# Scaling the sums instead of x, and a deeper ring of raw tiles, in a residual layer norm over A @ (x * W)

## The chip, the cores and the metric

One core of one Trainium2 chip. The metric is device microseconds of the kernel, the median of three runs. What can be told apart from no change here is about 1%.

## What is computed

```python
# x: 8192 x 128, adj: 8192 x 8192, W: 128, all float32
hidden = x * W
y = x + adj @ hidden
out = (y - mean(y, -1)) / sqrt(var(y, -1) + 1e-5)
```

adj is nearly all zeros, but is stored and read dense: 268 MB, against 4 MB for x and 4 MB for the output.

## The kernel before, in words

The host lays adj out as 256 tiles of 1 MB. A tile belongs to one of 16 groups (512 rows of the output) and one of 16 parts (512 rows of x); in SBUF it is 128 partitions by 4 chunks by 512 columns (`raw`). Groups run one after the other, and within a group the parts k = 0 to 15.

To keep float32 precision, each operand is split in a high half (a copy rounded to fp32r) and a low half (what the rounding left), and three products are summed: high by high, low of x by high of adj, high of x by low of adj. A tile takes this way:

- SyncE (SP) loads it into one of RING = 4 raw slots (L139). From the fifth tile on it first waits until VectorE has finished with the tile that held the slot (`lo_made`).
- ScalarE (ACT) makes `a_hi` (L188). It waits for the load, and for TensorE to have used the split slot (also 4).
- VectorE (DVE) makes `a_lo` = raw - a_hi (L236). This frees the raw slot.
- TensorE (PE) runs 12 matmuls of 512 columns into the group's PSUM bank: 8 that need `a_hi` alone (L337 with `h_hi`, L339 with `h_lo`), then 4 that need `a_lo` (L343).

In group 0 each tile also needs its part of hidden = x * W: SP loads the part into `x_sb` (L152), VectorE multiplies by W (L297, function `hidden`), ScalarE copies the high half (L203), GpSimd (POOL) subtracts for the low half (L225). x itself stays in SBUF for the residual.

When a group is done, its sums are transposed and normalised while the next group runs: ScalarE copies PSUM to `yT` after the third tile of the next group (L192, COPY_AFTER = 2), TensorE turns it in four 128x128 transposes (L352), VectorE adds x (L243), takes batch-norm statistics of four blocks (L247, L253), combines them in seven small operations, ScalarE takes the root (L196), VectorE refines the reciprocal and writes four normalised blocks (L288), SP stores them (L143). Groups 1 to 14 are a loop on each engine (`Fori`); group 0 and the last group are written out. In the last group, loads, splits and products go by single chunks.

Of the kernel before, what the change touches and what calls it, by code (L numbers as in the profile page):

```python
# [5 lines left out]
F32 = mybir.dt.float32  # L30
# [11 lines left out]
TURN_AFTER = 2
STATS_AFTER = 4
ROOT_AFTER = 6
NORM_AFTER = 7
STORE_AFTER = 15  # L50

def resnorm_program(nc, x, adj, w, ident, out):

    _, NC, F = x.shape
    TILES = adj.shape[0]
    TPG = NC // CHUNKS
    GROUPS = TILES // TPG
    BLOCKS = ROWS // P
    LAPS = TPG // RING  # L60
    assert F == P and TPG % RING == 0 and GROUPS * ROWS == NC * P

    def steps(g, k):

        if isinstance(g, int) and g == GROUPS - 1:
            return [(slice(c, c + 1), g * TPG + k * CHUNKS + c + 1) for c in range(CHUNKS)]
        return [(slice(0, CHUNKS), g * TPG + (k + 1))]

    def made_after(g, k):

        return steps(g, k)[-1][1] if k >= 0 else g * TPG + (k + 1)

    def is_fine(chunks):
        return chunks.stop - chunks.start < CHUNKS

    with ExitStack() as ctx:
# [6 lines left out]
        x_sb = sb("x_sb", [P, NC, F])  # L83
        h_hi = sb("h_hi", [P, NC, F], F32R)
        h_lo = sb("h_lo", [P, NC, F], F32R)
        h_full = sb("h_full", [P, 2, CHUNKS, F])
        w_sb = sb("w_sb", [P, F])
        ident_sb = sb("ident_sb", [P, P])
        raw = sb("raw", [P, RING, CHUNKS, ROWS])
        a_hi = sb("a_hi", [P, RING, CHUNKS, ROWS], F32R)  # L90
        a_lo = sb("a_lo", [P, RING, CHUNKS, ROWS], F32R)
        yT = sb("yT", [P, ROWS])
        z = sb("z", [P, BLOCKS, F])
        stats = sb("stats", [P, BLOCKS, 6])
# [18 lines left out]
        h_hi_made = sem("h_hi_made")
        h_lo_made = sem("h_lo_made")
# [16 lines left out]
        @block.sync  # L131
        def _(sp):
            def load(g, k):
                slot = k % RING
                for chunks, _ in steps(g, k):
                    signal = tile_loaded[slot]
                    if is_fine(chunks):
                        signal = chunk_loaded[slot][chunks.start]
                    sp.dma_start(raw[:, slot, chunks], adj[g * TPG + k, :, chunks]).then_inc(signal, 16)  # L139

            def store(g, b0=0, b1=BLOCKS):
                sp.wait_ge(rows_made, g * BLOCKS + b1)
                sp.dma_start(out[g, :, b0:b1], o_sb[:, b0:b1]).then_inc(consts_then_rows, 16)  # L143

            for k in range(TPG):
                cs = slice(k * CHUNKS, (k + 1) * CHUNKS)
                if k >= 2:  # L150
                    sp.wait_ge(h_made, k - 1)
                sp.dma_start(x_sb[:, cs], x[:, cs]).then_inc(x_loaded[k % 2], 16)  # L152
                if k == 0:
                    sp.dma_start(w_sb[:, :], w[:, :].to_broadcast([P, F])).then_inc(consts_then_rows, 16)
                    sp.dma_start(ident_sb[:, :], ident).then_inc(consts_then_rows, 16)
                if k >= RING:
                    sp.wait_ge(lo_made, k - RING + 1)
                load(0, k)

            def later_group(g):  # L160
                for k in range(TPG):
                    sp.wait_ge(lo_made, made_after(g, k - RING))
                    load(g, k)
                    if k == STORE_AFTER:
                        store(g - 1)

            with sp.Fori(1, GROUPS - 1) as g:
                later_group(g)
            later_group(GROUPS - 1)
            store(GROUPS - 1, 0, BLOCKS // 2)  # L170
            store(GROUPS - 1, BLOCKS // 2, BLOCKS)
            sp.wait_ge(consts_then_rows, CONSTS + 16 * (GROUPS + 1))

        @block.scalar
        def _(act):
            def split_tile(g, k):

                slot = k % RING
                if not (isinstance(g, int) and g == 0 and k < RING):
                    act.wait_ge(tile_used, g * TPG + (k - RING + 1))  # L180
                for chunks, _ in steps(g, k):
                    if is_fine(chunks):

                        act.wait_ge(chunk_loaded[slot][chunks.start], 16 * (k // RING + 1))
                    else:

                        act.wait_ge(tile_loaded[slot], (g * LAPS + (k // RING + 1)) * 16)
                    act.activation(a_hi[:, slot, chunks], raw[:, slot, chunks], ACT.Copy).then_inc(hi_made, 1)  # L188

            def copy_sums(g, bank):  # L190
                act.wait_ge(tile_used, (g + 1) * TPG)
                act.activation(yT[:, :], sums[:, bank], ACT.Copy).then_inc(sums_copied, 1)  # L192
# [7 lines left out]
            for k in range(TPG):  # L200
                cs = slice(k * CHUNKS, (k + 1) * CHUNKS)
                act.wait_ge(h_made, k + 1)
                act.activation(h_hi[:, cs], h_full[:, k % 2], ACT.Copy).then_inc(h_hi_made, 1)  # L203
                split_tile(0, k)

            def later_group(g):
                for k in range(TPG):
                    split_tile(g, k)
                    if k == COPY_AFTER:
                        copy_sums(g - 1, (g - 1) % 2)  # L210
                    if k == ROOT_AFTER:
                        take_root(g - 1)

            with act.Fori(1, GROUPS - 1) as g:
                later_group(g)
            later_group(GROUPS - 1)
            copy_sums(GROUPS - 1, (GROUPS - 1) % 2)
            take_root(GROUPS - 1)

        @block.gpsimd  # L220
        def _(pool):
            for k in range(TPG):
                cs = slice(k * CHUNKS, (k + 1) * CHUNKS)
                pool.wait_ge(h_hi_made, k + 1)
                pool.tensor_tensor(h_lo[:, cs], h_full[:, k % 2], h_hi[:, cs].bitcast(F32),  # L225
                                   ALU.subtract).then_inc(h_lo_made, 1)

        @block.vector
        def _(vec):
            def split_tile(g, k):  # L230
                slot = k % RING

                for chunks, made in steps(g, k):
                    vec.wait_ge(hi_made, made)
                    vec.tensor_tensor(a_lo[:, slot, chunks], raw[:, slot, chunks],  # L236
                                      a_hi[:, slot, chunks].bitcast(F32), ALU.subtract).then_inc(lo_made, 1)

            def residual(g):

                done = g * VEC_STEPS
                vec.wait_ge(sums_turned, g + 1)
                vec.tensor_tensor(z[:, :, :], turned[:, :, :], x_sb[:, bass.ds(g * BLOCKS, BLOCKS)],  # L243
                                  ALU.add).then_inc(vec_step, 1)
                vec.wait_ge(vec_step, done + 1)
                for b in range(BLOCKS // 2):
                    vec.bn_stats(stats[:, b], z[:, b]).then_inc(vec_step, 1)  # L247
# [43 lines left out]
            def hidden(k):  # L291
# [3 lines left out]
                if k >= 2:  # L295
                    vec.wait_ge(h_lo_made, k - 1)
# [99 lines left out]
```

## Time and profile before

| | us |
|---|---|
| median of 3 runs | 786.59 |
| lowest, highest run | 783.86, 790.01 |
| span of the profiled execution | 787.3 |
| TensorE busy in the span | 744.0 |
| VectorE busy | 670.2 |
| ScalarE busy | 519.4 |
| GpSimd busy | 40.8 |

The span runs from the first to the last instruction of the profiled execution. No time of that execution beside its span is given, so the span stands for it; it lies 0.7 us above the median of the runs. Matmuls are pipelined and their ends are modelled, so that TensorE's busy time says little: matmul starts are read instead. The mean granted TensorE clock was 0.998.

### The profile page before, as it was taken

How to read it: one execution, taken by the hardware profiler on the slowest of the kernel's cores; microseconds unless marked ns; L12 is line 12 of the kernel's file. 1: busy time of each engine (PE TensorE's matmuls, PEld its weight loads, DVE VectorE, ACT ScalarE, POOL GpSimd, SP SyncE). 2: the span in 40 equal slices, each digit the busy share in tenths (PEclk: the TensorE clock that was granted, in tenths of full speed). 3: DMA queues.
4: the chain of work that ended last, by engine and by line, in shares of the span. 5: the costliest groups of instructions: out<-in, count | busy, mean ns of one | idle time of the engine just before them, and what ended most of it. 6: DMA issues, size and time to landing. Idle time of an engine off the chain costs nothing.

```text
span 787.3 us, 9414 instructions
## 1 busy us (share of the span) xinstructions
PE 744.0 (95%) x3136; PEld 572.2 (73%) x3136; DVE 670.2 (85%) x640; ACT 519.4 (66%) x354; POOL 40.8 (5%) x20
## 2 busy tenths in 40 slices
PE   4889999999999999999999999999999999999996
PEld 3556777777887777777777877777777777777784
DVE  5998978989897897978879897897978878888996
ACT  5666666666766666666666666766666666666884
POOL 4663000000000000000000000000000000000000
PEclk9999999999999999999999999999999999999999
DMA  8999999999999999999999999999999999999993
GB/s 341 343 326 348 347 375 349 349 381 352 411 371 349 372 340 377 349 362 343 351 363 359 364 349 364 359 355 362 351 378 350 332 376 339 375 345 338 368 383 131
DMA packets 48824, 277.08 MB, mean 352 GB/s; under 512 B 5424, under 2 KB 5936, under 8 KB 18096
## 3 DMA queue, kind: packets, MB, share of 16 engines
q1 hardware_dynamic: 48816, 276.98, 94.8%
q8 instruction: 4, 0.07, 0.0%
q14 instruction: 4, 0.03, 0.0%
HBM read 272.76 MB, written 4.19 MB: 352 GB/s over the span
## 4 chain that ended last, share of the span: by engine, by line
DMA 43%; DVE 28%; ACT 12%; issue 9%; PE 6%; SPq 1%; DVEq 0%; ACTq 0%
DMA raw<-adj_l 43%; DVE a_lo L236 22%; ACT a_hi L188 12%; PE sums L343 2%; DVE h_full L297 2%; PE sums L337 2%; PE sums L339 2%; DVE z L243 1%; DVE stats L253 1%; DVE stats L247 0%; SPq L139 0%; DVE gap L257 0%; DVE o_sb L288 0%; DVE gap L262 0%; DVE newton L278 0%
## 5 line engine op out<-in xcount | busy, mean ns | idle before, releaser
L236 DVE TENSOR_TENSOR a_lo<-raw,a_hi 128x2048 fp32r<-128x2048 f32 (+1 forms) x304 | 588.0, 1954 | 98.8 <-ACT a_hi L188 96.7
L188 ACT ACTIVATE a_hi<-raw 128x2048 fp32r<-128x2048 f32 (+1 forms) x304 | 499.1, 1647 | 209.8 <-DMA raw<-adj_l 192.7
L337 PE MATMUL sums<-a_hi,h_hi 128*128 128x512 f32 x1024 | 405.7, 396 | 13.7 <-ACT a_hi L188 13.4
L339 PE MATMUL sums<-a_hi,h_lo 128*128 128x512 f32 x1024 | 400.3, 391 | 0.0
L343 PE MATMUL sums<-a_lo,h_hi 128*128 128x512 f32 x1024 | 295.3, 402 | 22.0 <-DVE a_lo L236 21.1
L343 PEld LDWEIGHTS sums<-a_lo,h_hi 128*128 128x128 f32 x1024 | 183.3, 188 | 97.5 <-DVE a_lo L236 64.2
L337 PEld LDWEIGHTS sums<-a_hi,h_hi 128*128 128x128 f32 x1024 | 192.7, 188 | 67.9 <-ACT a_hi L188 11.5
L339 PEld LDWEIGHTS sums<-a_hi,h_lo 128*128 128x128 f32 x1024 | 192.9, 188 | 39.6
L225 POOL TENSOR_TENSOR h_lo<-h_full,h_hi 128x512 fp32r<-128x512 f32 x16 | 40.6, 2538 | 26.9 <-ACT h_hi L203 26.9
L297 DVE TENSOR_TENSOR h_full<-x_sb,w_sb 128x512 f32<-128x512 f32 x16 | 26.2, 1639 | 8.0 <-DMA ident_sb<-ident_l 5.5
L203 ACT ACTIVATE h_hi<-h_full 128x512 fp32r<-128x512 f32 x16 | 10.1, 631 | 23.9 <-DVE h_full L297 23.9
L196 ACT ACTIVATE root<-var 128x4 f32<-128x4 f32 x16 | 3.3, 204 | 26.0 <-DVE var L266 26.0
L288 DVE TENSOR_SCALAR o_sb<-z,mean,rstd 128x128 f32<-128x128 f32 x64 | 17.8, 341 | 0.0
L243 DVE TENSOR_TENSOR z<-turned,x_sb 128x512 f32<-128x512 f32 x16 | 10.9, 683 | 4.0 <-PE turned L352 4.0
L192 ACT ACTIVATE yT<-sums 128x512 f32 (+1 forms) x16 | 9.2, 577 | 3.4 <-PE sums L343 3.4
L352 PE MATMUL turned<-ident_sb,yT 128*128 128x128 f32 x64 | 9.6, 272 | 0.7 <-ACT yT L192 0.7
L352 PEld LDWEIGHTS turned<-ident_sb,yT 128*128 128x128 f32 x64 | 7.9, 139 | 3.1 <-ACT yT L192 1.1
L247 DVE BATCH_NORM_STATS2 stats<-z 128x6 f32<-128x128 f32 x32 | 7.8, 285 | 0.6
L253 DVE BATCH_NORM_STATS2 stats<-z 128x6 f32<-128x128 f32 x32 | 7.7, 282 | 0.0
L261 DVE TENSOR_SCALAR mean<-mean 128x4 f32<-128x4 f32 x16 | 2.7, 170 | 0.6
L256 DVE TENSOR_TENSOR mean<-stats 128x4 f32<-128x4 f32 x16 | 2.7, 166 | 0.6
L280 DVE SCALAR_TENSOR_TENSOR rstd<-newton,rstd 128x4 f32<-128x4 f32 x16 | 2.6, 163 | 0.5
(14 smaller groups left out, 22.6 us busy)
## 6 DMA issues: line engine op xcount, KB each, us to landing
raw<-adj_l SPq DMA_DIRECT2D x240, 1024.0 KB, 7.1
raw<-adj_l SPq DMA_DIRECT2D x64, 256.0 KB, 6.9
x_sb<-x_l SPq DMA_DIRECT2D x16, 256.0 KB, 4.7
out_l<-o_sb SPq DMA_DIRECT2D x15, 256.0 KB, 7.6
out_l<-o_sb SPq DMA_DIRECT2D x2, 128.0 KB, 1.7
w_sb<-w_l SPq DMA_DIRECT2D x1, 64.0 KB, 3.1
ident_sb<-ident_l SPq DMA_DIRECT2D x1, 64.0 KB, 3.8
```

What stands on the lines that cost most here:

```text
L188: act.activation(a_hi[:, slot, chunks], raw[:, slot, chunks], ACT.Copy).then_inc(hi_made, 1)
L203: act.activation(h_hi[:, cs], h_full[:, k % 2], ACT.Copy).then_inc(h_hi_made, 1)
L225: pool.tensor_tensor(h_lo[:, cs], h_full[:, k % 2], h_hi[:, cs].bitcast(F32), ALU.subtract).then_inc(h_lo_made, 1)
L236: vec.tensor_tensor(a_lo[:, slot, chunks], raw[:, slot, chunks], a_hi[:, slot, chunks].bitcast(F32), ALU.subtract).then_inc(lo_made, 1)
L243: vec.tensor_tensor(z[:, :, :], turned[:, :, :], x_sb[:, bass.ds(g * BLOCKS, BLOCKS)], ALU.add).then_inc(vec_step, 1)
L253: vec.bn_stats(stats[:, b], z[:, b]).then_inc(vec_step, 1)
L288: vec.tensor_scalar(o_sb[:, b], z[:, b], mean[:, b:b + 1], rstd[:, b:b + 1], ALU.subtract, ALU.mult).then_inc(rows_made, 1)
L297: vec.tensor_tensor(h_full[:, k % 2], x_sb[:, cs], w_sb[:, :].unsqueeze(1).to_broadcast([P, CHUNKS, F]), ALU.mult).then_inc(h_made, 1)
L337: pe.matmul(sums[:, bank], h_hi[:, k * CHUNKS + c], a_hi[:, slot, c], start=(k == 0 and c == 0), stop=False)
L339: pe.matmul(sums[:, bank], h_lo[:, k * CHUNKS + c], a_hi[:, slot, c], start=False, stop=False)
L343: mm = pe.matmul(sums[:, bank], h_hi[:, k * CHUNKS + c], a_lo[:, slot, c], start=False, stop=(k == TPG - 1 and c == CHUNKS - 1))
L352: t = pe.transpose(turned[:, b], yT[:, b * P:(b + 1) * P], ident_sb[:, :])
```

## The change

- `x` is split directly (`x_hi`, `x_lo`); nothing is multiplied by W at the start. W is applied as a scale per partition when ScalarE copies the sums to `yT` (L199). x is not kept: the residual is `x_hi + x_lo` (L266, `xr`).
- The low half of x is made by VectorE (L253). GpSimd has no work left.
- 8 raw slots (RAW) beside 4 slots of each half (SPLIT). x parts come through 4 work slots, which later hold `yT`, `z`, `xr` and `o_sb`.
- Tiles 0 to 63 take groups 0 to 3 in turn for each part of x, so 4 tiles use one part before the next is needed. Groups 4 to 15 follow one by one. Six PSUM banks hold the sums, two the transposed ones. The normalisation of a group starts at its `bases` tile, at least APART = 10 tiles after the one before.
- The first tile and the first part of x are loaded and split by chunks; the last group goes by whole tiles.
- Statistics are combined by `bn_aggr` (L281). Rows are centred and scaled by ScalarE (L210, L214) in place of VectorE, except half of the last group's. The copy of the sums stands after the second tile that follows the group, and the transposes on TensorE after the first.
- All loops are written out.

```diff
-RING = 4
+RAW = 8
+SPLIT = 4
+BANKS = 6
+TOGETHER = 4
+XIN = 4
...
+def tile_order(groups, per_group):
+    first = [(g, k) for k in range(per_group) for g in range(TOGETHER)]
+    return first + [(g, k) for g in range(TOGETHER, groups) for k in range(per_group)]
...
+            for c in range(CHUNKS):
+                sp.dma_start(work[:, 0, c], x[0, :, c]).then_inc(x_chunk_loaded[c], 16)
+                sp.dma_start(raw[:, 0, c], adj[0, :, c]).then_inc(chunk_loaded[c], 16)
+            for t in range(1, TILES):
+                if t >= RAW:
+                    sp.wait_ge(lo_made, split_of(t - RAW))
+                sp.dma_start(raw[:, t % RAW], adj[t]).then_inc(tile_loaded[t % RAW], 16)
...
+                if g == TOGETHER // 2 and t < TOGETHER * PARTS and k + 1 < PARTS:
+                    load_part(k + 1)
...
+            def split_tile(t):
+                act.wait_ge(tile_loaded[t % RAW], raw_lap(t))
+                if t >= SPLIT:
+                    act.wait_ge(tile_used, t - SPLIT + 1)
+                act.activation(a_hi[:, t % SPLIT], raw[:, t % RAW], ACT.Copy).then_inc(hi_made, 1)
...
+            def copy_sums(g):
+                act.wait_ge(tile_used, max(t for t, (h, _) in enumerate(order) if h == g) + 1)
+                if g >= 1:
+                    act.wait_ge(sums_turned, g)
+                act.activation(yT, sums[:, g % BANKS], ACT.Copy, scale=w_col).then_inc(sums_copied, 1)
...
+                for b in range(b0, b1):
+                    act.activation(o_sb[:, b], z[:, b], ACT.Identity, bias=moments[:, b, 0:1],
+                                   scale=-1.0).then_inc(rows_centred, 1)
+                for b in range(b0, b1):
+                    act.wait_ge(rows_centred, g * BLOCKS + b - b0 + 1)
+                    act.activation(o_sb[:, b], o_sb[:, b], ACT.Copy,
+                                   scale=nrstd[:, b:b + 1]).then_inc(rows_made, 1)
...
+            def split_part(k):
+                vec.wait_ge(x_hi_made, part_of(k))
+                cs = slice(k * CHUNKS, (k + 1) * CHUNKS)
+                vec.tensor_tensor(x_lo[:, cs], work[:, k % XIN], x_hi[:, cs].bitcast(F32),
+                                  ALU.subtract).then_inc(x_lo_made, 1)
...
+            def residual(g):
+                if g >= 1:
+                    vec.wait_ge(z_made, 2 * g)
+                cs = slice(g * BLOCKS, (g + 1) * BLOCKS)
+                vec.tensor_tensor(xr, x_hi[:, cs].bitcast(F32), x_lo[:, cs].bitcast(F32),
+                                  ALU.add).then_inc(residual_made, 1)
...
+            def variance(g):
+                for b in range(BLOCKS):
+                    vec.wait_ge(stats_made, g * BLOCKS + b + 1)
+                    vec.bn_aggr(moments[:, b], stats[:, b]).then_inc(moments_made, 1)
+                vec.wait_ge(moments_made, (g + 1) * BLOCKS)
+                vec.tensor_scalar(var[:, :], moments[:, :, 1], EPS, None, ALU.add).then_inc(var_made, 1)
...
-            def hidden(k):
-                cs = slice(k * CHUNKS, (k + 1) * CHUNKS)
-                vec.wait_ge(x_loaded[k % 2], 16 * (k // 2 + 1))
-                if k >= 2:
-                    vec.wait_ge(h_lo_made, k - 1)
-                vec.tensor_tensor(h_full[:, k % 2], x_sb[:, cs],
-                                  w_sb[:, :].unsqueeze(1).to_broadcast([P, CHUNKS, F]),
-                                  ALU.mult).then_inc(h_made, 1)
```

SyncE at the start of the program, before: `x_sb` is x, `raw` the ring of adj tiles; in brackets the semaphores that an instruction waits for.

```order
L152 DMA x_sb<-x_l 128x512
L154 DMA w_sb<-w_l 128x128
L155 DMA ident_sb<-ident_l 128x128
L139 DMA raw<-adj_l 128x2048
L152 DMA x_sb<-x_l 128x512
L139 DMA raw<-adj_l 128x2048
L152 DMA x_sb<-x_l 128x512 [waits h_made]
L139 DMA raw<-adj_l 128x2048
```

The same place now, from the last two chunk loads of the first tile on; `work` holds the parts of x.

```order
L159 DMA work<-x_l 128x128
L160 DMA raw<-adj_l 128x512
L164 DMA raw<-adj_l 128x2048 x2
L152 DMA work<-x_l 128x512
L164 DMA raw<-adj_l 128x2048 x4
L152 DMA work<-x_l 128x512
L164 DMA raw<-adj_l 128x2048
L164 DMA raw<-adj_l 128x2048 [waits lo_made]
L166 DMA consts_sb<-consts_l 128x129
```

Before, a part of x went out with every tile, the third of them after a wait. Now tiles 1 to 7 and two parts go out with no wait, and a part of x stands after every fourth tile.

VectorE in the first tiles, before: `h_full` is x * W, `a_lo` the low half of a tile.

```order
L297 TENSOR_TENSOR h_full<-x_sb,w_sb 128x512 [waits x_loaded1]
L236 TENSOR_TENSOR a_lo<-raw,a_hi 128x2048 [waits hi_made]
L297 TENSOR_TENSOR h_full<-x_sb,w_sb 128x512 [waits h_lo_made,x_loaded0]
L236 TENSOR_TENSOR a_lo<-raw,a_hi 128x2048 [waits hi_made]
L297 TENSOR_TENSOR h_full<-x_sb,w_sb 128x512 [waits h_lo_made,x_loaded1]
```

The same place now, from the last chunk of the first tile on.

```order
L300 TENSOR_TENSOR x_lo<-work,x_hi 128x128 [waits x_hi_made]
L303 TENSOR_TENSOR a_lo<-raw,a_hi 128x512 [waits hi_made]
L258 TENSOR_TENSOR a_lo<-raw,a_hi 128x2048 [waits hi_made] x3
L253 TENSOR_TENSOR x_lo<-work,x_hi 128x512 [waits x_hi_made]
L258 TENSOR_TENSOR a_lo<-raw,a_hi 128x2048 [waits hi_made] x4
```

The product with W between each two tiles is gone, and a subtraction of the same shape stands between each four.

ScalarE after a group's last tile, before (group 0 and the three tiles that follow, and the root further on): `yT` is the copy of the sums.

```order
L188 ACTIVATE a_hi<-raw 128x2048 [waits tile_loaded2,tile_used]
L192 ISA [waits tile_used]
L192 ACTIVATE yT<-sums 128x512
L188 ACTIVATE a_hi<-raw 128x2048 [waits tile_loaded3,tile_used]
L180 REGISTER_ALU
```

The same place now (groups 1 and 2); `work` is `yT` in L199 and the output rows in L210 and L214.

```order
L193 ACTIVATE a_hi<-raw 128x2048 x7
L203 ACTIVATE root<-var 128x4
L193 ACTIVATE a_hi<-raw 128x2048 x3
L199 ACTIVATE work<-sums,consts_sb 128x512
L210 ACTIVATE work<-work,moments 128x128 x4
L214 ACTIVATE work<-work,nrstd 128x128 x4
```

The copy moved one tile nearer to the group's end, and eight activations of 128x128 are new on ScalarE.

## Rows read from the trace of the kernel before

**Rows 1.** The page: span, and busy time of each engine.

```profile
span 787.3 us, 9414 instructions
PE 744.0 (95%) x3136; PEld 572.2 (73%) x3136; DVE 670.2 (85%) x640; ACT 519.4 (66%) x354; POOL 40.8 (5%) x20
```

**Rows 2.** Chain that ended last: start us, length us, work.

```profile
2.12 5.83 DMA raw<-adj_l
...
384.52 7.53 DMA raw<-adj_l
392.13 1.93 ACT a_hi L188
394.08 2.30 DVE a_lo L236
396.55 7.64 DMA raw<-adj_l
...
484.39 8.65 DMA raw<-adj_l
...
497.48 6.87 DMA raw<-adj_l
```

**Rows 3.** Groups by line and form: busy us, mean ns, idle before, releasers.

```profile
L188 ACT ACTIVATE a_hi<-raw 128x2048 fp32r<-128x2048 f32 x240 | 459.8, 1918 | 205.6 <-DMA raw<-adj_l 190.6 <-PE sums L343 14.4
...
L243 DVE TENSOR_TENSOR z<-turned,x_sb 128x512 f32<-128x512 f32 x16 | 10.9, 683 | 4.0 <-PE turned L352 4.0
...
L192 ACT ACTIVATE yT<-sums 128x512 f32 x14 | 8.1, 575 | 0.0
...
L253 DVE BATCH_NORM_STATS2 stats<-z 128x6 f32<-128x128 f32 x32 | 7.7, 282 | 0.0
```

**Rows 4.** The page's DMA queues: packets, MB, share of 16 engines.

```profile
q1 hardware_dynamic: 48816, 276.98, 94.8%
q8 instruction: 4, 0.07, 0.0%
```

**Rows 5.** Timeline of ScalarE, 481.9 to 505 us: start, length, idle before.

```profile
493.06 1.92 ACT L188 ACTIVATE a_hi<-raw 128x2048 fp32r<-128x2048 f32 x1 [1.18 <-DMA raw<-adj_l]
495.58 1.92 ACT L188 ACTIVATE a_hi<-raw 128x2048 fp32r<-128x2048 f32 x1 [0.60 <-DMA raw<-adj_l]
...
501.29 1.92 ACT L188 ACTIVATE a_hi<-raw 128x2048 fp32r<-128x2048 f32 x1 [0.85 <-DMA raw<-adj_l]
504.37 1.92 ACT L188 ACTIVATE a_hi<-raw 128x2048 fp32r<-128x2048 f32 x1 [1.16 <-DMA raw<-adj_l]
```

**Rows 6.** Stretches: busy PE, PEld, DVE, ACT, POOL; clock, DMA share, GB/s.

```profile
536.00:543.00 7.00, 6.82 (x29) 4.97 (x29) 5.25 (x3) 3.99 (x4) 0.00 (x0) 1.00 1.02 423
...
80.00:760.00 680.00, 662.68 (x2817) 514.07 (x2816) 580.41 (x559) 454.44 (x290) 0.00 (x0) 1.00 0.97 359
```

**Rows 7.** Timeline of TensorE: 482 to 488 us, and a group's transposes.

```profile
482.26 1.07 PE L343 MATMUL sums<-a_lo,h_hi 128*128 128x512 f32 x4
...
487.70 1.07 PE L343 MATMUL sums<-a_lo,h_hi 128*128 128x512 f32 x4
...
502.95 1.07 PE L343 MATMUL sums<-a_lo,h_hi 128*128 128x512 f32 x4
...
504.21 0.48 PE L337 MATMUL sums<-a_hi,h_hi 128*128 128x512 f32 x1
```

**Rows 8.** Timeline of VectorE in group 0.

```profile
21.63 2.28 DVE L236 TENSOR_TENSOR a_lo<-raw,a_hi 128x2048 fp32r<-128x2048 f32 x1
...
25.53 2.28 DVE L236 TENSOR_TENSOR a_lo<-raw,a_hi 128x2048 fp32r<-128x2048 f32 x1
```

**Rows 9.** Timeline of SyncE's queue, the first issues.

```profile
0.75 0.38 SPq L152 DMA_DIRECT2D x_sb<-x_l  x1
...
3.07 0.43 SPq L139 DMA_DIRECT2D raw<-adj_l  x1
```

**Rows 10.** The last group's end: ScalarE's copy after the last product.

```profile
779.11 0.60 ACT L192 ACTIVATE yT<-sums 128x512 f32<-128x512 f32 x1 [3.41 <-PE sums L343]
```

More of the change, by code:

```diff
@@ L37, with norm_bases, resnorm_program, at @@
 CHUNKS = 4
-RING = 4
+RAW = 8
[3 more added lines that the diff above has]
+XIN = 4
 EPS = 1e-5
+TURN_AFTER = 1
 COPY_AFTER = 2
[L46 to L55, printed above, removed]
+RESIDUAL_AFTER = 2
+STATS_AFTER = 5
+VAR_AFTER = 7
+FACTOR_AFTER = 9
+NORM_AFTER = 12
+STORE_AFTER = 22
+APART = 10
+def tile_order(groups, per_group):
+    first = [(g, k) for k in range(per_group) for g in range(TOGETHER)]
+    return first + [(g, k) for g in range(TOGETHER, groups) for k in range(per_group)]
+def norm_bases(order, groups):
+    bases = []
+    for g in range(groups):
+        base = max(t for t, (h, _) in enumerate(order) if h == g) + 1
+        if bases and g < groups - 1:
+            base = max(base, bases[-1] + APART)
+        bases.append(base)
+    return bases
+def resnorm_program(nc, x, adj, consts, out):
+    PARTS, _, _, F = x.shape
     TILES = adj.shape[0]
-    TPG = NC // CHUNKS
-    GROUPS = TILES // TPG
+    GROUPS = TILES // PARTS
     BLOCKS = ROWS // P
[L60 to L74, printed above, removed]
+    LAST = GROUPS - 1
+    assert F == P and GROUPS * ROWS == PARTS * CHUNKS * P
+    order = tile_order(GROUPS, PARTS)
+    bases = norm_bases(order, GROUPS)
+    after = {(base - 1): g for g, base in enumerate(bases)}
+    def at(t, offset):
+        g = after.get(t - offset)
+        return None if g == LAST else g
+    def new_part(t):
+        g, k = order[t]
+        return k if g == 0 else None
+    def split_of(t):
+        return t + CHUNKS
+    def part_of(k):
+        return k + CHUNKS
     with ExitStack() as ctx:
@@ L132, in _ @@
         def _(sp):
[L133 to L143, printed above, removed]
@@ L148, in _ @@
-            for k in range(TPG):
-                cs = slice(k * CHUNKS, (k + 1) * CHUNKS)
-                if k >= 2:
[L151 to L172, printed above, removed]
+            def load_part(k):
+                if k >= XIN:
+                    sp.wait_ge(x_lo_made, part_of(k - XIN))
+                sp.dma_start(work[:, k % XIN], x[k]).then_inc(x_loaded[k % XIN], 16)
@@ L175, in _ @@
         def _(act):
[L176 to L188, printed above, removed]
@@ L228, in _ @@
+            act.wait_ge(tile_used, TILES)
+            for half in range(2):
+                cols = slice(half * ROWS // 2, (half + 1) * ROWS // 2)
+                act.activation(yT[:, cols], sums[:, LAST % BANKS, cols], ACT.Copy,
+                               scale=w_col).then_inc(sums_copied, 1)
+            take_root(LAST)
+            norm_rows(LAST, BLOCKS // 2, BLOCKS)
         @block.vector
         def _(vec):
[L230 to L237, printed above, removed]
@@ new lines, in products @@
+            def products(t):
+                g, k = order[t]
+                bank, slot = g % BANKS, t % SPLIT
+                if k == 0 and g >= BANKS:
+                    pe.wait_ge(sums_copied, g - BANKS + 1)
+                if new_part(t) is not None:
+                    pe.wait_ge(x_lo_made, part_of(k))
+                pe.wait_ge(hi_made, split_of(t))
+                for c in range(CHUNKS):
+                    pe.matmul(sums[:, bank], x_hi[:, k * CHUNKS + c], a_hi[:, slot, c],
+                              start=(k == 0 and c == 0), stop=False)
+                    pe.matmul(sums[:, bank], x_lo[:, k * CHUNKS + c], a_hi[:, slot, c],
+                              start=False, stop=False)
+                pe.wait_ge(lo_made, split_of(t))
+                for c in range(CHUNKS):
+                    mm = pe.matmul(sums[:, bank], x_hi[:, k * CHUNKS + c], a_lo[:, slot, c],
+                                   start=False, stop=(k == PARTS - 1 and c == CHUNKS - 1))
```

331 lines of the change are left out of this document (181 added, 150 removed).

## The prediction

> **What bounds the kernel now.** I read the page first: TensorE is busy 95% of a span of 787.3 us [rows 1]. That looks like the bound, but overlapping matmuls make it say little, so I looked for TensorE's own pace. Where all its inputs are there, two tiles take 487.70 - 482.26 = 5.44 us [rows 7], so 2.72 us a tile; 256 tiles at that pace are 696 us. The span is 91 us longer, so something else holds it back.
>
> Next the chain of waits. In the loop it repeats one piece: a load in flight, ScalarE's split 1.93 us, VectorE's split 2.30 us, and at once the next load, which could not be issued before [rows 2]. From 384.52 to 396.55 us that is 12.0 us for one turn of a ring of 4 slots, so 3.0 us a tile. The loop is bound by the ring: 7.5 us in flight plus 4.5 us of splitting, over 4. ScalarE's line agrees: 190.6 us of its idle time was ended by loads [rows 3].
>
> Does the load fly long because the DMA engines are full, or because loads are issued late? This decides the case. Over 80 to 760 us the engines are busy 0.97 of the time and move 359 GB/s [rows 6], which looks full. But from 536 to 543 us the share is 1.02 and the rate 423 GB/s [rows 6]. So a busy engine is not always an engine at its best: packet time stretches. ScalarE's timeline tells when. The load issued at 484.39 took 8.65 us [rows 2], so it stood behind others, and its tile is split at 493.06; the next starts at 495.58, 2.52 us later [rows 5]. The load issued at 497.48, after less lead, took 6.87 us [rows 2] and its tile came 3.08 us after the one before (501.29 to 504.37) [rows 5]. A load with others ahead of it follows them at 2.5 us; one issued when the queue is nearly dry comes late. I take it that the stretching is mostly the start-up of a queue that has run dry.
>
> Last, group 0. There VectorE is never idle, and its tiles lie 25.53 - 21.63 = 3.90 us apart [rows 8], since a product with W stands between them. Sixteen such tiles cost 16 x (3.90 - 2.72) = 19 us over TensorE's pace.
>
> **The change part by part.**
>
> *Eight raw slots.* A slot still needs about 4.5 us of splitting, but the other seven can be loaded meanwhile: seven tiles at 2.5 us are 17 us of work on the queue, well over the start-up and the splitting together. The queue stays fed, and the loads come at 2.5 us a tile, under TensorE's 2.72. The bound from below is 276.98 MB [rows 4] at 423 GB/s = 655 us. If every packet kept the time it has now and only idle DMA time went, it would be 0.948 x 787.3 = 746 us [rows 1, 4]. I take the fast end, because it is what loads with a lead show, and keep 746 for a rival.
>
> A rule speaks against this. The Trainium skill ("DMA: Bandwidth & Descriptors", Specifications) gives about 358 GB/s as what HBM lends one core, and says that for loads the HBM side binds; by that the loads alone are 277 / 358 = 774 us, an estimate. The 423 GB/s of [rows 6] disagrees, and the Trainium skill ("HBM Reference", Specifications) has a core that streams alone at about 425. The trace agrees with the second.
>
> *First groups in turn, W moved to the sums.* Over the first 64 tiles VectorE now needs four splits and one 128x512 subtraction (683 ns by the like form, [rows 3]) for four tiles: 4 x 2.28 + 0.68 = 9.8 us, against TensorE's 10.9. The loads for four tiles and one part are 4 x 2.5 + 0.6 = 10.6 us. Both are below TensorE, the loads narrowly. The 19 us go. SyncE's waits for parts of x lie behind tiles that it has loaded 8 ahead, so nothing queues behind them. W costs nothing: it is a scale on a copy that exists.
>
> *Start.* SyncE issues 0.46 us apart (0.75 to 3.07 for five steps) [rows 9], so the eight chunk loads are out by 4.0 us and tile 1 at 4.4. With some 3 us to land, the first tile is there at 7.0, tile 1 at 9.5, tile 2 at 12.0, a part of x, tile 3 at 15.1. Its splits take 1.93 + 2.30 and its last four products 0.9, so TensorE ends tile 3 at 20.2. Tiles 1 and 2 end at 14.6 and 17.4, so that from here TensorE's own pace is the later one.
>
> *Normalising a group.* On VectorE the sum for one group is one addition of 683 ns, two half additions (400 ns each, an estimate from the same row), four statistics of 282 ns, and nine small ones; these I take at 160 to 282 ns, the lower end from 4-column work that is shorter than the statistics. That is 4.1 to 5.1 us a group, and with 16 splits of 2.2 to 2.3 us about 41 us, under TensorE's 43.5. Groups 0 to 6 are normalised 10 tiles apart: 10 x 2.28 + 4.6 = 27.4 against 27.2, level; the four split slots carry it. The row writes go to ScalarE: eight activations of 128x128, at most 575 ns each [rows 3], 4.6 us; ScalarE has 16 x (2.72 - 1.92) = 12.8 us free per group. GpSimd's work ends, and nobody waits for it any more.
>
> *The copy of the sums* waits one tile earlier than before. When TensorE sets the pace, ScalarE has split the second tile after the group while TensorE still has two tiles of the group to do, so it stands idle about 2 x 2.72 - 1.93 = 3.5 us. Behind the copy are queued the splits of the third and fourth tile. After the copy (0.58 us) the third tile's halves are there at 0.58 + 1.93 + 2.30 = 4.8 us; TensorE needs the low half of it two tiles and eight products later, 2 x 2.72 + 1.81 = 7.3 us after the group's end. Covered by 2.5 us, so it costs nothing.
>
> *Transposes* stay on TensorE's path, since TensorE is now the bound: 504.21 - 502.95 = 1.26 us in place of the 0.91 of four products [rows 7], 0.35 us for each of 15 groups = 5.2 us.
>
> *End.* From the last product to the end it is now 787.3 - 779.1 = 8.2 us [rows 10]; the new end does as many steps on half tiles. I keep 8.2, within 1.5.
>
> **Sum.** 20.2 + 252 x 2.72 (685.4) + 5.2 + 8.2 = 719.0. I add 5 us for tiles that come late in the first 64, where the loads have 0.1 us a tile to spare. 724 us, 63 below the span. The span is 0.7 us above the median of the runs, so I compare directly: 724 against 786.6, 8% faster.
>
> **The rivals.**
>
> *The DMA engines stay slow.* Packets keep their stretched time: 746 us, plus 3 at the start and 10 after the last load, 759 us. For it: the share of 0.97 [rows 6] leaves little idle time to win. Against: 423 GB/s at the same share [rows 6].
>
> *The loads run at 359 GB/s whatever is queued.* 276.98 / 359 = 772, plus the same 13, 785 us: no change. Against it stands the same stretch of 423. The rule of about 358 GB/s that the Trainium skill states (see above) would have it so.
>
> *Splitting cannot follow.* ScalarE's idle 3.5 us at each copy, or its eight row writes, is not covered by four split slots: 15 x 2 to 15 x 3.5 us on top of 724, 754 to 776 us. For it: ScalarE and VectorE are left only four split slots although the raw ring is eight deep. Against: the 2.5 us of cover.
>
> *Written-out code starves TensorE.* This is the slow side. Four fetches of 0.07 MB in all [rows 4] served code for 48 written-out tiles; 256 tiles need some five times that, about 0.4 MB or 24 fetches. If each holds TensorE for the 7.5 us that a load flies, that is 180 us on 724, 904 us; slower than before from 62 / 24 = 2.6 us a fetch. Against: group 0 is written out today too, and its tiles go at VectorE's pace of 3.90 us [rows 8], with no slower one among those shown.
>
> **How the numbers follow.** I give 0.72 to the forecast, whose own range is 713 (no tile late, a short end) to 740 (every tile 0.06 us late); 0.12 to slow DMA engines, 0.06 to the splitting; 0.05 to no gain; 0.05 to the code fetches and to any other loss. A measurement of this kernel tells about 1% from no change. So faster 0.90, same 0.05, slower 0.05. The range of 8 in 10 takes the forecast's own and most of the next two: 713 to 759.
>
> **What would show it.** Right: TensorE's tiles 2.72 to 2.75 us apart from tile 4 to the end, its idle time near nothing after 20 us; ScalarE's waits for loads gone from 190 us to under 20, and in their place waits for TensorE; the flight of a load longer, 12 to 20 us, at an unchanged or higher rate near 390 GB/s; SyncE waiting for slots. Group 0's 3.9 us spacing gone. Wrong: ScalarE still waits mostly for loads (DMA engines slow), TensorE waits for `a_hi` after each group's end (splitting), or TensorE has gaps that no semaphore ends (code).

## Result and profile after

| | before | after |
|---|---|---|
| median, us | 785.23 (4 runs, 778.57 to 790.01) | 746.81 (4 runs, 746.18 to 747.34) |
| span of the profiled execution, us | 787.3 | 744.4 |

The ratio is 0.950, with an interval of 0.9435 to 0.9562: 5.0% faster. The forecast was 724 us, 8% faster; the time lies inside the range, 22.8 us above the point.

The page of the kernel after: busy time of each engine, DMA queues (packets, MB, share), and the chain that ended last by engine; it answers to [rows 1, 4].

```profile
span 744.4 us, 7909 instructions
PE 729.1 (98%) x3136; PEld 584.4 (79%) x3136; DVE 633.4 (85%) x537; ACT 544.0 (73%) x437; POOL 0.2 (0%) x4
q1 hardware_dynamic: 42624, 276.91, 94.1%
q8 instruction: 24, 0.39, 0.2%
PE 97%; DMA 1%; ACT 0%; SPq 0%; DVE 0%; issue 0%; ACTq 0%; DVEq 0%
```

Before, the chain went round the ring of loads and splits [rows 2]; now 97% of it is TensorE. The waits of the kernel after (who, for whom: total us, times, longest) answer to the idle times in [rows 3]:

```profile
ACT a_hi L193 <- PE sums L368: 125.7, 148, 1.3
ACT work L199 <- PE sums L368: 29.0, 8, 3.7
ACT a_hi L193 <- DMA raw<-adj_l: 25.0, 29, 1.9
PE sums L362 <- ACT a_hi L193: 2.1, 1, 2.1
```

ScalarE waited 190.6 us for loads [rows 3]; now it waits 25.0 us for them and 125.7 us for TensorE. TensorE waits for a high half once in the tile loop, 2.1 us in tile 1. So it sets the end from then on, and its pace is the thing to read. The same point of four tiles in a row, from TensorE's timeline (start, length, operation):

```profile
20.80 1.09 PE L368 MATMUL sums<-a_lo,x_hi 128*128 128x512 f32 x4
...
23.60 1.09 PE L368 MATMUL sums<-a_lo,x_hi 128*128 128x512 f32 x4
24.53 0.40 PE L362 MATMUL sums<-a_hi,x_hi 128*128 128x512 f32 x1
...
26.40 1.09 PE L368 MATMUL sums<-a_lo,x_hi 128*128 128x512 f32 x4
...
186.00 1.09 PE L368 MATMUL sums<-a_lo,x_hi 128*128 128x512 f32 x4
186.93 0.60 PE L377 MATMUL turned<-consts_sb,work 128*128 128x128 f32 x4
187.28 0.48 PE L362 MATMUL sums<-a_hi,x_hi 128*128 128x512 f32 x1
...
189.22 1.09 PE L368 MATMUL sums<-a_lo,x_hi 128*128 128x512 f32 x4
```

A tile takes 23.60 - 20.80 = 2.80 us with nothing waited for, where the same 12 products took 2.72 before [rows 7]. With a group's transposes it takes 189.22 - 186.00 = 3.22, so 0.42 more; the mean of the 15 groups is 0.427.

The forecast's sum can now be set against the span, term by term:

| term | forecast | after |
|---|---|---|
| TensorE begins tile 4 | 20.2 | 24.53 |
| 252 tiles | 252 x 2.72 = 685.4 | 252 x 2.80 = 705.6 |
| 15 turns of a group | 5.2 | 15 x 0.427 = 6.4 |
| from the last product to the end | 8.2 | 7.9 |
| added for late tiles | 5 | 0 |
| sum | 724.0 | 744.4 |

The pace is 20.2 of the 20.4 us. The rest cancels. Of the 22.8 us between forecast and median, the other 2.4 lie outside this sum: the profiled execution took 746.18 us, 1.8 more than its span, which the forecast took for the time, and the median lies 0.6 above that execution.

### The profile page after: what moved, and what is told of

The parts are those of the page before. It is cut to its first block, busy times and chain, and to the rows that moved or that the text cites. A ratio compares the mean times of both kernels' runs of the same rounds, so it can differ in the third digit from the quotient of the medians.

```text
span 744.4 us, 7909 instructions
## 1 busy us (share of the span) xinstructions
PE 729.1 (98%) x3136; PEld 584.4 (79%) x3136; DVE 633.4 (85%) x537; ACT 544.0 (73%) x437; POOL 0.2 (0%) x4
## 4 chain that ended last, share of the span: by engine, by line
PE 97%; DMA 1%; ACT 0%; SPq 0%; DVE 0%; issue 0%; ACTq 0%; DVEq 0%
PE sums L364 32%; PE sums L362 32%; PE sums L368 32%; DMA raw<-adj_l 1%; PE turned L377 1%; ACT a_hi L193 0%; SPq L160 0%; SPq L159 0%; DVE stats L276 0%; DVE work L271 0%; ACT work L210 0%; ACT work L243 0%; PE turned L399 0%; ACTq L79 0%; ACT work L214 0%
## 5 line engine op out<-in xcount | busy, mean ns | idle before, releaser
L258 DVE TENSOR_TENSOR a_lo<-raw,a_hi 128x2048 fp32r<-128x2048 f32 x255 | 576.7, 2287 | 90.8 <-ACT a_hi L193 90.1
L193 ACT ACTIVATE a_hi<-raw 128x2048 fp32r<-128x2048 f32 x255 | 485.3, 1917 | 151.2 <-PE sums L368 125.7
L362 PE MATMUL sums<-a_hi,x_hi 128*128 128x512 f32 x1020 | 404.4, 396 | 2.1 <-ACT a_hi L193 2.1
L364 PE MATMUL sums<-a_hi,x_lo 128*128 128x512 f32 x1020 | 404.5, 397 | 0.0
L368 PE MATMUL sums<-a_lo,x_hi 128*128 128x512 f32 x1020 | 279.1, 395 | 0.0
L362 PEld LDWEIGHTS sums<-a_hi,x_hi 128*128 128x128 f32 x1020 | 191.7, 188 | 48.5 <-ACT a_hi L193 2.7
L364 PEld LDWEIGHTS sums<-a_hi,x_lo 128*128 128x128 f32 x1020 | 191.9, 188 | 46.6
L368 PEld LDWEIGHTS sums<-a_lo,x_hi 128*128 128x128 f32 x1020 | 191.4, 188 | 47.0
L199 ACT ACTIVATE work<-sums,consts_sb 128x512 f32<-128x512 f32 x15 | 10.2, 680 | 29.0 <-PE sums L368 29.0
L210 ACT ACTIVATE work<-work,moments 128x128 f32<-128x128 f32 x62 | 19.7, 391 | 0.8 <-DVE nrstd L295 0.8
L214 ACT ACTIVATE work<-work,nrstd 128x128 f32<-128x128 f32 x62 | 19.8, 392 | 0.0
L266 DVE TENSOR_TENSOR work<-x_hi,x_lo 128x512 f32<-128x512 f32 x16 | 10.9, 684 | 0.0
L253 DVE TENSOR_TENSOR x_lo<-work,x_hi 128x512 fp32r<-128x512 f32 x15 | 10.3, 684 | 0.0
L383 PE MATMUL sums<-a_hi,x_hi 128*128 128x512 f32 x4 | 3.0, 747 | 6.2 <-ACT a_hi L222 6.2
L383 PEld LDWEIGHTS sums<-a_hi,x_hi 128*128 128x128 f32 x4 | 1.2, 298 | 7.4 <-ACT a_hi L222 7.3
```

Source lines behind the costliest of these rows:

```text
L193: act.activation(a_hi[:, t % SPLIT], raw[:, t % RAW], ACT.Copy).then_inc(hi_made, 1)
L210: act.activation(o_sb[:, b], z[:, b], ACT.Identity, bias=moments[:, b, 0:1], scale=-1.0).then_inc(rows_centred, 1)
L214: act.activation(o_sb[:, b], o_sb[:, b], ACT.Copy, scale=nrstd[:, b:b + 1]).then_inc(rows_made, 1)
L253: vec.tensor_tensor(x_lo[:, cs], work[:, k % XIN], x_hi[:, cs].bitcast(F32), ALU.subtract).then_inc(x_lo_made, 1)
L258: vec.tensor_tensor(a_lo[:, t % SPLIT], raw[:, t % RAW], a_hi[:, t % SPLIT].bitcast(F32), ALU.subtract).then_inc(lo_made, 1)
L266: vec.tensor_tensor(xr, x_hi[:, cs].bitcast(F32), x_lo[:, cs].bitcast(F32), ALU.add).then_inc(residual_made, 1)
```

## The experiments

### What slows a matmul from 226.7 to 233.3 ns

The first theory was that this place sets the pace; its rivals were the written-out code, other work beside TensorE, and the DMA engines running fuller.

`e1_moved_32` adds 32 bytes behind `consts_sb` (distance 64 modulo 256):

```diff
         consts_sb = sb("consts_sb", [P, P + 1])
+        sb("gap_to_64", [P, 8])
```

> The changed kernel with 32 unused bytes per partition behind the 516-byte constants tile, so that raw, a_hi and a_lo start at a multiple of 64 bytes (before they started 32 bytes past one; in the kernel before the change they started at one). Theory A, the place of TensorE's moving operand costs 7 ns a matmul: tiles 2.72 us apart in place of 2.80, span 744.4 - 256 x 0.08 = 724 us, about 0.92 of the kernel before. Rival B, the 0.08 us come from the written-out code, the six PSUM banks or the faster loads: 2.80 us a tile and 744 to 747 us as it is.

`e6_moved_2048` puts `consts_sb` elsewhere (distance 0):

```diff
+        sb("gap_to_2048", [P, 480])
         x_hi = sb("x_hi", [P, PARTS * CHUNKS, F], F32R)
         x_lo = sb("x_lo", [P, PARTS * CHUNKS, F], F32R)
-        consts_sb = sb("consts_sb", [P, P + 1])
...
         work = sb("work", [P, XIN, CHUNKS, F])
+        consts_sb = sb("consts_sb", [P, P + 1])
```

> The changed kernel with the constants tile moved behind the others and a gap in front, so that x_hi, x_lo, raw, a_hi and a_lo all start at a multiple of 2048 bytes. Theory A with 64 bytes as all that counts: the same as the run with 32 bytes moved, 2.72 us a tile, 724 us. Theory A2, a coarser boundary counts too and is part of the 2.72: tiles under 2.72 us, at the least 12 x 512 columns at 2.4 GHz = 2.56 us, and then loads at 2.5 us and VectorE at 2.3 to 2.6 us share the bound, 685 to 715 us. Rival B: 744 to 747 us.

TensorE's timeline in `e1_moved_32`, then in `e6_moved_2048`:

```profile
300.71 1.08 PE L369 MATMUL sums<-a_lo,x_hi 128*128 128x512 f32 x4
...
303.46 1.08 PE L369 MATMUL sums<-a_lo,x_hi 128*128 128x512 f32 x4
```

```profile
302.01 1.07 PE L369 MATMUL sums<-a_lo,x_hi 128*128 128x512 f32 x4
...
304.73 1.07 PE L369 MATMUL sums<-a_lo,x_hi 128*128 128x512 f32 x4
```

2.75 us a tile, and 2.72. So at 64 bytes the pace is neither of the two that were expected, and no layout brought less than 2.72 (theory A2). The times follow: `e1_moved_32` 734.04 us, ratio 0.934 (0.9293 to 0.9381); `e6_moved_2048` 727.7 us, ratio 0.925 (0.9207 to 0.9294). Nothing but addresses was changed, so the rivals that go by code or by load fall: at 160 to 180 us `e6_moved_2048` loads at 427 GB/s, not below the 422 of the kernel after.

`e2_before_moved_32` does the reverse, 32 bytes into the kernel before:

```diff
+        sb("gap_of_32", [P, 8])
         raw = sb("raw", [P, RING, CHUNKS, ROWS])
```

> The kernel before with 32 unused bytes in front of raw, so that raw, a_hi and a_lo start 32 bytes past a 128-byte boundary there too. Theory A: where TensorE is not kept waiting (the last group) matmuls lie 0.2333 us apart in place of 0.2267, the group 64 x 3 x 0.0067 = 1.3 us longer; in the loop the ring still bounds, so the whole is 0 to 5 us slower, 786 to 791 us. Rival B, the place costs nothing and the written-out code or the banks do: 0.2267 us and no change.

Its timeline in the last group, where no input is late:

```profile
777.23 0.39 PE L338 MATMUL sums<-a_hi,h_hi 128*128 128x512 f32 x1
...
779.32 0.40 PE L338 MATMUL sums<-a_hi,h_hi 128*128 128x512 f32 x1
```

Nine matmuls in 2.09 us are 232 ns each: the old kernel slows as the new one did. Its time is 790.93 us, ratio 1.0027 (0.9994 to 1.006), no change, since the ring and not TensorE bounded it. So in the kernel before either place gave the same time, and the time could not show what the place is worth.

The next two ask which place counts. `e7_moved_96` lets `a_hi` start at a multiple of 128 while the distance is 128:

```diff
         consts_sb = sb("consts_sb", [P, P + 1])
+        sb("gap_to_128", [P, 24])
```

> The changed kernel with 96 unused bytes behind the constants tile: raw, a_hi and a_lo start at a multiple of 128 bytes, the weights where they were. So far 32 bytes past a 128-byte boundary gave 2.80 us a tile, 64 bytes past one 2.747, 2048-byte starts 2.720. Theory A128, a start at a multiple of 128 bytes is what the moving operand needs: 2.72 us a tile, 727 us like the run at 2048 bytes. Rival, the coarser boundary or the gap in front of the weights made the rest: 2.75 us a tile, 733 us.

`e8_weights_moved_32` (distance 96) leaves `a_hi` at a multiple of 128 as in `e6_moved_2048`, and moves x by 32 bytes; the edit is against `e6_moved_2048`, as are the two after it:

```diff
-        sb("gap_to_2048", [P, 480])
+        sb("gap_off_32", [P, 488])
         x_hi = sb("x_hi", [P, PARTS * CHUNKS, F], F32R)
         x_lo = sb("x_lo", [P, PARTS * CHUNKS, F], F32R)
+        sb("gap_back", [P, 24])
```

> As the run at 2048 bytes, but x_hi and x_lo (the weights) start 32 bytes past a 128-byte boundary, while raw, a_hi and a_lo start at one. Theory, only the moving operand's place counts, since weight loads are hidden beside matmuls: 2.72 us a tile, a span of 726 us. Rival, every operand of TensorE counts: 2.75 to 2.80 us a tile, 733 to 746 us.

TensorE's timeline in `e7_moved_96`, then in `e8_weights_moved_32`:

```profile
302.35 1.10 PE L369 MATMUL sums<-a_lo,x_hi 128*128 128x512 f32 x4
...
305.15 1.10 PE L369 MATMUL sums<-a_lo,x_hi 128*128 128x512 f32 x4
```

```profile
303.45 1.09 PE L370 MATMUL sums<-a_lo,x_hi 128*128 128x512 f32 x4
...
306.25 1.09 PE L370 MATMUL sums<-a_lo,x_hi 128*128 128x512 f32 x4
```

Both are at 2.80 (745.15 us, ratio 0.946, 0.9418 to 0.9502; and 746.86 us in a single run). So two theories fell: that `a_hi` must start at a multiple of 128 (it does in `e7_moved_96`, where the rival's 2.75 did not come either), and that only the place of the moving operand counts (it is a multiple of 128 in `e8_weights_moved_32`). What was left is the distance between the two.

`e11_both_moved_32` moves both operands of `e6_moved_2048` by 32 bytes, so that the distance stays 0 modulo 256:

```diff
-        sb("gap_to_2048", [P, 480])
+        sb("gap_off_32", [P, 488])
```

> As the run at 2048 bytes, but weights and moving operand both start 32 bytes past a 2048-byte boundary. So far, with the distance from x_hi to a_hi taken modulo 256 bytes: 0 gave 2.72 us a tile (three kernels), 64 gave 2.747, 32, 96 and 128 gave 2.80. Theory D, the distance between the two operands counts and not where each starts: distance 0 again, 2.72 us a tile, 727 us. Rival, each operand has to start at its own boundary (256 bytes or a like one): 2.75 to 2.80 us a tile, 735 to 747 us.

`e12_256_apart` is `e6_moved_2048` with 256 bytes more between the two:

```diff
         x_lo = sb("x_lo", [P, PARTS * CHUNKS, F], F32R)
+        sb("gap_of_256", [P, 64])
```

> As the run at 2048 bytes, but the moving operand starts 256 bytes past a 2048-byte boundary and the weights at one. Theory D with a period of 256 bytes: 2.72 us a tile and a span of 726 us. Rival, the period is 512 bytes (the width of one weight slice) or more: 2.80 us a tile, 745 us.

TensorE's timeline in `e11_both_moved_32`, then in `e12_256_apart`:

```profile
301.56 1.07 PE L369 MATMUL sums<-a_lo,x_hi 128*128 128x512 f32 x4
...
304.28 1.07 PE L369 MATMUL sums<-a_lo,x_hi 128*128 128x512 f32 x4
```

```profile
302.16 1.07 PE L370 MATMUL sums<-a_lo,x_hi 128*128 128x512 f32 x4
...
304.88 1.07 PE L370 MATMUL sums<-a_lo,x_hi 128*128 128x512 f32 x4
```

Both run at 2.72: 727.17 us, ratio 0.921 (0.9152 to 0.927), and 728.27 us in a single run. Moving both together costs nothing, moving one does. Over all runs:

| distance of `a_hi` from `x_hi`, modulo 256 bytes | a tile | a matmul |
|---|---|---|
| 0 (three layouts, and the kernel before) | 2.72 us | 226.7 ns |
| 64 | 2.75 us | 229 ns |
| 32, 96, 128 | 2.80 us | 233.3 ns |

### What the ring and the turns bring

`e3_ring_4` is the kernel after with the ring of before, `e4_no_turns` with groups that follow one by one from the start, and `e10_ring_4_no_turns` has both edits at once. All three keep the distance at 32 modulo 256.

```diff
-RAW = 8
+RAW = 4
```

> The changed kernel with 4 raw slots in place of 8, the rest as it is. Theory, the ring's depth is what freed the loads: the loop turns in about 12.0 us for 4 slots again, 2.9 to 3.0 us a tile, TensorE waits for splits and ScalarE for loads, 765 to 785 us. Rival, the depth matters little and the gain came from the first groups: 2.80 us a tile, 745 to 750 us.

```diff
-TOGETHER = 4
+TOGETHER = 1
...
+            load_part(1)
             for t in range(1, TILES):
...
+                vec.wait_ge(x_lo_made, part_of(PARTS - 1))
                 if g >= 1:
```

The two added lines load the second part of x, which the loop from tile 1 on no longer does, and keep the residual from a work slot that a part of x still holds.

> The changed kernel with groups one after the other from the start (no turns), so that each of the first 16 tiles needs a new part of x; VectorE waits once for the last part before it first uses the slot again. Theory, with W gone from the start a part of x costs VectorE 0.68 us and the loads 0.6 us, so that the loads take 3.1 us a tile against TensorE's 2.80 for 16 tiles: 5 us more, 750 to 753 us. Rival, the turns are what took the 19 us of group 0 away: 760 to 766 us.

> The changed kernel with 4 raw slots and no turns of the first groups, so that what is left of the change is W on the sums, x in two halves, the lighter normalisation and the written-out code. Theory, ring and turns are worth what they were worth alone, 24 and 5.5 us: 747 + 24 + 5.5 = 776 us, and the 9 to 12 us below the kernel before belong to W and the rest, in the first 16 tiles above all (2.97 us of VectorE a tile in place of 3.90, 15 us). Rival, ring and turns cover each other (a deep ring also carries the first parts of x): 783 to 790 us, no gain left.

| | turns | no turns |
|---|---|---|
| 8 raw slots | 746.81 (0.950) | 752.27 (0.957, 0.9509 to 0.9628) |
| 4 raw slots | 770.98 (0.982, 0.9753 to 0.9892) | 775.86 (0.985, 0.981 to 0.9891) |

They ran in three sets, beside which the kernel before had medians of 785.23 us (8 slots with turns), 788.02 (one edit) and 788.07 (both), so differences between the cells carry a doubt of some 3 us.

The waits of `e3_ring_4`:

```profile
ACT a_hi L193 <- DMA raw<-adj_l: 206.4, 209, 3.5
...
PEld sums L368 <- DVE a_lo L258: 23.5, 48, 0.6
PEld sums L362 <- ACT a_hi L193: 13.8, 19, 2.7
```

ScalarE waits for loads for 206.4 us again, and TensorE's weight loads wait 48 times for a low half, 23.5 us together, and 19 times for a high half, 13.8 us. Weight loads overlap matmuls, so these waits are not the loss itself; they are more than the 24.2 us that the short ring costs. Its chain shows the old loop:

```profile
412.23 7.18 DMA raw<-adj_l
...
419.44 1.93 ACT a_hi L193
...
421.39 2.30 DVE a_lo L258
...
423.71 7.22 DMA raw<-adj_l
```

One turn of the four slots is 423.71 - 412.23 = 11.5 us, 2.87 a tile, against 2.80 for TensorE. In `e4_no_turns` such waits for low halves came to 5.7 us in 11 waits. What it loses is 5.5 us, under the 1% that times can tell, so the trace has to show it. TensorE's first product of tile 16 in the kernel after, in `e4_no_turns` and in the kernel before:

```profile
58.13 0.40 PE L362 MATMUL sums<-a_hi,x_hi 128*128 128x512 f32 x1
```

```profile
63.62 0.39 PE L364 MATMUL sums<-a_hi,x_hi 128*128 128x512 f32 x1
```

```profile
71.19 0.39 PE L337 MATMUL sums<-a_hi,h_hi 128*128 128x512 f32 x1
```

The whole 5.5 us stand there: 1.5 by the start of tile 5, and 4.0 in tiles 5 to 15, which lie 3.0 to 3.3 us apart. The two losses add: 24.2 + 5.5 = 29.7, and both together cost 29.1. That either would cover the other's absence (783 to 790 us) is refuted.

### Whether the written-out code matters

`e5_before_unrolled` writes out the loops of the kernel before, on SyncE, ScalarE, VectorE and TensorE:

```diff
-            with pe.Fori(1, GROUPS - 1) as g:
+            for g in range(1, GROUPS - 1):
```

> The kernel before with its loops written out and nothing else changed. Theory: the loops' branches and waits against registers cost next to nothing, since the ring bounds; 780 to 788 us, and no gaps on TensorE that no semaphore ends. Rival, code fetches starve TensorE: over 2 us for each of some 24 fetches, 830 us or more. Rival, the branches were part of the cost: 765 to 775 us.

787.52 us, ratio 0.9987 (0.9952 to 1.0022). It makes 24 fetches of 0.39 MB in all, as the kernel after does. Writing the code out neither costs nor gains there. So the 12 us (1.5%) by which `e10_ring_4_no_turns` (775.86) beats the kernel before (788.07) belong to the rest of the change: W on the sums, x in halves, the normalisation, the chunks at the start and the whole tiles at the end. By edits these were not taken apart. The traces place a part: `e10_ring_4_no_turns` begins tile 16 at 63.49 us, 7.7 before the 71.19 of the kernel before, although its tile 1 begins 1.4 us later; so this part was won between, where the product with W stood.

### A better start

`e9_three_first_loads` takes the layout of `e6_moved_2048` and loads the first part of x in one piece and the first tile in two:

```diff
-            for c in range(CHUNKS):
-                sp.dma_start(work[:, 0, c], x[0, :, c]).then_inc(x_chunk_loaded[c], 16)
-                sp.dma_start(raw[:, 0, c], adj[0, :, c]).then_inc(chunk_loaded[c], 16)
+            sp.dma_start(work[:, 0], x[0]).then_inc(x_chunk_loaded[0], 16)
+            for c in range(0, CHUNKS, 2):
+                sp.dma_start(raw[:, 0, c:c + 2], adj[0, :, c:c + 2]).then_inc(chunk_loaded[c], 16)
...
```

> The run at 2048 bytes with the first part of x in one load and the first tile in two, in place of eight chunk loads. Theory, eight small issues at 0.46 us put tile 1 late (it was split from 12.3 us on, TensorE waited for it and ran its matmuls 0.43 us apart until 17.9 us): with three issues tile 1 is there by 9 to 10 us and the end comes 2 to 3 us sooner, 724 to 726 us. Rival, the first bytes come at the pace of the DMA engines whatever the issues, and TensorE starts later because its first chunk is twice as long: 728 to 730 us.

TensorE's timeline, the first matmuls of tiles 0, 1 and 3:

```profile
6.97 0.79 PE L384 MATMUL sums<-a_hi,x_hi 128*128 128x512 f32 x1 [6.97 <-ACT a_hi L223]
...
12.63 0.71 PE L363 MATMUL sums<-a_hi,x_hi 128*128 128x512 f32 x1 [0.18 <-ACT a_hi L194]
13.18 0.39 PE L365 MATMUL sums<-a_hi,x_lo 128*128 128x512 f32 x1
13.41 0.39 PE L363 MATMUL sums<-a_hi,x_hi 128*128 128x512 f32 x1
...
18.70 0.39 PE L363 MATMUL sums<-a_hi,x_hi 128*128 128x512 f32 x1
```

Tile 0 begins later (6.97 against 5.60 us in the kernel after), but tile 3 begins at 18.70 where `e6_moved_2048` begins it at 23.08. Tile 1 of `e6_moved_2048`, and its stretch from 16 to 18 us (busy of PE, PEld, DVE, ACT and POOL, granted clock, DMA share, GB/s):

```profile
14.87 0.79 PE L363 MATMUL sums<-a_hi,x_hi 128*128 128x512 f32 x1 [2.51 <-ACT a_hi L194]
15.46 0.63 PE L365 MATMUL sums<-a_hi,x_lo 128*128 128x512 f32 x1
```

```profile
16.00:18.00 2.00, 2.00 (x6) 1.54 (x5) 1.84 (x2) 1.26 (x1) 0.00 (x0) 0.50 1.00 422
```

So the 4.4 us have two parts. Tile 1 begins 2.2 us sooner, and its products take 3.35 us in place of 5.28. In `e6_moved_2048` TensorE had waited 2.51 us before tile 1 and ran it at a granted clock of 0.50, the 1.2 GHz level; here it had waited 0.18 us, and the products come 0.23 us apart from the second on. The time is 724.0 us (723.13 to 726.04), ratio 0.918 (0.9156 to 0.9208): the fastest version, ahead of both kernels.

## Why the prediction was right, and where it was off

**What bounds.** Right: the ring did. With 8 slots TensorE does, and SyncE waits for slots, as its own waits in the kernel after show:

```profile
SPq L164 <- DVE a_lo L258: 597.7, 247, 5.8
```

With 4 slots again (`e3_ring_4`) 24.2 us come back.

**Loads.** The forecast took the fast end, 423 GB/s, because loads with a lead came at 2.5 us. The stretches of the kernel after (span, busy of PE, PEld, DVE, ACT and POOL with counts, granted clock, DMA share, GB/s):

```profile
20.00:40.00 20.00, 20.00 (x88) 16.05 (x87) 18.65 (x10) 14.37 (x9) 0.00 (x0) 1.00 1.02 417
...
160.00:180.00 20.00, 20.00 (x88) 16.05 (x87) 17.47 (x10) 14.88 (x10) 0.00 (x0) 1.00 1.02 422
...
500.00:520.00 20.00, 20.00 (x90) 16.11 (x89) 15.41 (x9) 13.74 (x9) 0.00 (x0) 1.00 0.97 368
```

At a share of 1.02 the engines move 417 to 422 GB/s for some 200 us, until the ring is full; then they wait for slots and go at TensorE's demand, with a share of 0.97 again. From the one stretch to the other the rate falls by 13% and the share by 5%, so a share near 1 says little, as the forecast held. The rivals of slow DMA engines and of 359 GB/s fall. The rule of about 358 GB/s in the Trainium skill ("DMA: Bandwidth & Descriptors", Specifications) does not bound this core, as the 417 to 422 show; the 425 of the Trainium skill ("HBM Reference", Specifications) agrees within 2%. The sign "12 to 20 us of flight" held only while the ring filled: the median flight of a tile is 15.5 us between 100 and 200 us, but 7.1 between 300 and 600, where most slots hold loaded tiles that wait for TensorE and fewer loads are under way at once; over the whole run it is 7.7. ScalarE's waits for loads fell to 25.0 us, a little over the sign's 20.

**TensorE's pace: the term that was mis-sized.** "252 x 2.72" took the pace of [rows 7] for granted, because the products are the same. It is 2.80 here, for the layout that the 129th column brought: 20.2 us. This put the time above the forecast's own 713 to 740, into the part of the range that was held for slow DMA engines and late splits, neither of which came. That it still lies inside the range is luck. With the distance put right, `e6_moved_2048` has a span of 726.3 us. For the pace at 2.72, the Trainium skill ("TensorE: Matmul & The Clock Gate", "Wait — 56ns, not 53.3ns?") states N / 2.4 GHz + 2.5 ns, which is 215.7 ns for 512 columns. No layout here reaches it, the best being 226.7 ns.

**The start.** "TensorE ends tile 3 at 20.2" came out at 24.53. ScalarE's timeline of the kernel after:

```profile
9.88 0.63 ACT L222 ACTIVATE a_hi<-raw 128x512 fp32r<-128x512 f32 x1 [0.59 <-DMA raw<-adj_l]
12.34 1.91 ACT L193 ACTIVATE a_hi<-raw 128x2048 fp32r<-128x2048 f32 x1 [1.83 <-DMA raw<-adj_l]
```

The last chunk landed at 9.88 instead of 7.0 and tile 1 at 12.34 instead of 9.5, so 2.8 us late. Another 1.6 us come from tile 1 itself, whose first eight products stand at half pace on TensorE's timeline:

```profile
14.31 0.79 PE L362 MATMUL sums<-a_hi,x_hi 128*128 128x512 f32 x1 [2.09 <-ACT a_hi L193]
14.90 0.63 PE L364 MATMUL sums<-a_hi,x_lo 128*128 128x512 f32 x1
15.32 0.63 PE L362 MATMUL sums<-a_hi,x_hi 128*128 128x512 f32 x1
...
17.46 0.63 PE L364 MATMUL sums<-a_hi,x_lo 128*128 128x512 f32 x1
```

They lie 0.427 us apart, eight of them 3.4 us in place of 1.8. TensorE had waited 2.09 us before them. The forecast had no term for this. `e9_three_first_loads` wins 4.4 us of the start back (tile 3 at 18.70 against 23.08).

**Group 0.** "The 19 us go": they did, in the sense of the forecast, since after tile 1 no tile takes longer than TensorE's own pace. Tile 16 begins 13.1 us sooner than before (58.13 against 71.19), of which the turns bring 5.5 (`e4_no_turns`).

**Late tiles.** The 5 us added for the first 64 tiles were not needed: after tile 1 TensorE waits for no half. By their size they made up for the start's 4.3, which is luck.

**Transposes.** 0.427 us instead of 0.35, because the first product after them takes longer too (0.48 against 0.40). [rows 7] show this 0.48; the forecast counted only up to where that product begins.

**Splitting.** The copy of the sums did make ScalarE wait up to 3.7 us (forecast 3.5), and TensorE did not feel it. The scale by W was not quite free, as "W costs nothing" had it: the copy takes 680 ns, where the plain one took 575 [rows 3], but off TensorE's path. This rival falls.

**Code.** 24 fetches and 0.39 MB, as worked out, at no cost (`e5_before_unrolled`, and no gap in TensorE's line). The slow side falls.

**End.** 7.9 against 8.2, which were counted from the start of ScalarE's copy; from there it is 7.7 now.

**The range.** Its low end doesn't follow from its own words: with no tile late the sum is 719.0, and with an end 1.5 us shorter 717.5, not 713.

Open stays why the distance counts: the runs show that it does, and a period of 256 bytes fits all of them, but not what happens inside. Distances of 160, 192 and 224 bytes weren't tried, nor a different distance for `x_lo` or `a_lo`. `raw` moved with `a_hi` in every layout; that its place has no part in this is argued (TensorE doesn't read it), not shown. Why many small first loads land late was not taken apart either.

## What to carry to other kernels

A change that moves the bound to another engine makes that engine's pace the largest term, and a pace read while something else bounded must be looked at again for the new layout: one column more in a small constant tensor cost 20 us here. Where TensorE bounds, try a few distances between its two operands; it costs one line. A busy DMA share near 1 doesn't tell full engines from starved ones; the spacing of loads issued with a lead and of those without does.

## What the hardware showed that was not expected

- Matmuls of 512 fp32r columns came 226.7, 229 or 233.3 ns apart, by the distance of their two operands in SBUF modulo 256 bytes; moving both together by 32 bytes changed nothing.
- At the start of the program matmuls came 0.427 us apart, which for 512 columns is the 1.2 GHz level, while the page's row of granted clocks shows 9 tenths or more in every slice. In `e6_moved_2048` the row of 16 to 18 us shows 0.50 at this spacing, in the kernel after 1.00: the spacing is the surer sign.
- Smaller first pieces did not bring an earlier start: three first loads in place of eight brought tile 3 on TensorE 4.4 us forward, 2.2 of them because tile 1 began sooner and 1.9 because its products did not run at half pace.
